# Weight and input loads in another order, sixteen output products moved into the last head, and the residual added by accumulating stores

**Trace summary.** The page is one execution under the profiler, slowest core; times in us unless marked ns, Lnnn a source line. Parts: engine busy times, 40 slices in busy tenths (PEclk is TensorE's granted clock), DMA queues, the critical chain, the costliest instruction groups (busy, mean ns, idle before and its releaser), DMA issues.

```text
span 1193.9 us, 18560 instructions; the slowest of 8 cores (1176.4 to 1193.9 us)
## 1 busy us (share of the span) xinstructions
PE 1069.4 (90%) x5416; PEld 504.6 (42%) x5416; DVE 750.8 (63%) x1557; ACT 541.2 (45%) x1110; POOL 160.6 (13%) x295
## 2 busy tenths in 40 slices
PE   0599997899999989999999989998987499999996
PEld 0354543444444444444444434443433144444442
DVE  0567768679879768778778769778867502221111
ACT  0455432467567467567567466556646400000000
POOL 2000000111211111111111111110111003111111
PEclk9999999989999999999999999999988799999998
DMA  9966342676967967967989896973794598965551
GB/s 171 249 211 214 113 116 90 105 149 149 186 144 151 154 135 150 188 148 141 187 165 166 171 176 111 185 189 92 160 198 110 129 327 181 269 194 163 158 147 71
DMA packets 229698, 194.36 MB, mean 163 GB/s; under 512 B 184664, under 2 KB 184792, under 8 KB 227552
## 3 DMA queue, kind: packets, MB, share of 16 engines
q1 hardware_dynamic: 202144, 108.18, 44.2%
q0 software_dynamic: 27456, 84.99, 28.1%
HBM read 125.45 MB, written 44.60 MB: 142 GB/s over the span
## 4 chain that ended last, share of the span: by engine, by line
PE 69%; DVE 11%; issue 8%; DMA 8%; ACT 2%; DVEq 0%; SPq 0%; ACTq 0%; POOLq 0%; POOL 0%
PE ps_j L684 13%; PE ps_t L684 12%; PE ps_s L811 9%; PE ps_t L788 5%; PE ps_s L770 5%; PE ps_j L811 5%; PE ps_t L811 5%; PE ps_s L771 4%; PE ps_s L684 3%; PE ps_j L788 3%; DVE nmx L1026 3%; PE ps_s L670 3%; DMA pt<-es 2%; DMA xt<-X 2%; DMA y_dram<-xy 2%
## 5 line engine op out<-in xcount | busy, mean ns | idle before, releaser
L1026 DVE TENSOR_REDUCE nmx<-ps_s 128x1 f32<-128x128 f32 (+15 forms) x128 | 164.9, 1288 | 69.6 <-PE ps_s L773 69.5
L1135 ACT ACTIVATE eg<-kpb,nmg,qp 128x128 bf16<-128x128 bf16 (+14 forms) x120 | 148.7, 1239 | 44.5 <-DVE es L1040 42.9
L770 PE MATMUL ps_s<-kT,qT 128*128 128x512 bf16 (+2 forms) x320 | 115.5, 361 | 32.9 <-ACT es L1148 31.0
L684 PE MATMUL ps_t<-xnT,qf 128*128 128x512 bf16 x512 | 118.0, 384 | 5.7 <-DMA qf<-tern 5.7
L684 PE MATMUL ps_j<-xnT,qf 128*128 128x512 bf16 x512 | 115.7, 379 | 0.0
L771 PE MATMUL ps_s<-kT,qT 128*128 128x512 bf16 (+2 forms) x320 | 112.4, 363 | 0.0
L684 PE MATMUL ps_j<-xnT,wq 128*128 128x512 bf16 x480 | 112.0, 388 | 0.0
L684 PE MATMUL ps_t<-xnT,wq 128*128 128x512 bf16 x480 | 111.1, 385 | 0.0
L1148 ACT ACTIVATE es<-ps_s,nmx 128x1024 bf16<-128x1024 f32 x64 | 71.3, 1114 | 84.0 <-DVE nmx L1026 84.0
L1040 DVE TENSOR_TENSOR es<-es,eg 128x128 bf16<-128x128 bf16 (+15 forms) x128 | 92.9, 726 | 14.0 <-DVE es L1037 0.9
L1153 ACT ACTIVATE es<-ps_s,nmx 128x128 bf16<-128x128 f32 (+3 forms) x64 | 47.3, 740 | 118.6 <-DVE nmx L1026 90.5
(11 more groups left out here) (182 smaller groups left out, 1682.4 us busy)
## 6 DMA issues: line engine op xcount, KB each, us to landing
xt<-X SPq DMA_DIRECT2D x16, 1024.0 KB, 7.1
xy<-XT SPq DMA_DIRECT2D x64, 256.0 KB, 4.9
y_dram<-xy POOLq DMA_DIRECT2D x64, 256.0 KB, 5.0
yb<-y_dram SPq DMA_DIRECT2D x64, 256.0 KB, 6.2
OUTT<-yb POOLq DMA_DIRECT2D x64, 256.0 KB, 4.3
wf<-WF POOLq DMA_DIRECT2D x26, 512.0 KB, 7.5
wq<-WQ POOLq DMA_DIRECT2D x32, 256.0 KB, 7.6
ao_dram<-ao POOLq DMA_DIRECT2D x64, 128.0 KB, 3.9
```

Of the source, the lines that this page charges most:

```text
L684: m = pe.matmul(o, weight(c), xnT[:, x:x + 512], start=c == 0, stop=c == NCH - 1)
L770: pe.matmul(o, q0, kT[:, k0:k0 + w], start=True, stop=False)
L1026: ve.reduce_max(nmx[s % 2][:], ps_s[:, b0:b0 + (s % NT + 1) * 128], AX.X, negate=True).then_inc(v_mx, 1)
L1135: ac.activation(e[:, 0:kl - 128], kpb[h % 2][:, 0:kl - 128], AF.Exp, bias=nmg[:, s:s + 1], scale=qp[:, s:s + 1], accum_out=sm[:, 3:4])
```

**Starting point.**

| what | value |
| --- | --- |
| median of 3 runs | 1201.38 us (1196.83 to 1203.33) |
| profiled execution | 1195.47 us |
| its span on the slowest core | 1193.9 us (cores 1176.4 to 1193.9) |
| TensorE matmuls busy | 1069.4 us (90%) |
| VectorE busy | 750.8 us (63%) |
| ScalarE busy | 541.2 us (45%) |
| moved by DMA | 194.36 MB, mean 163 GB/s |

**Computes.**

```python
# per core: x [2048, 2048] f32; H=8 heads, KVH=2, DH=256
xn = layernorm(x)
q, k, v = xn@Wq, xn@Wk, xn@Wv;  q, k = rope(q), rope(k)
a = softmax(causal(q k^T / 16)) @ v
qp, kp = q[..., :3]@dirs[h], k[..., :3]@dirs[h]
geo = softmax(causal(qp[:, None] * kp[None, :])) @ v
att = (a + head_scales * (geo - a)) @ Wo
tern = where(w > t, 1, where(w < -t, -1, 0))   # t = 0.7*mean|w| of the row
out = x + att + xn @ tern.T + bias
```

**Patch.** Three things are changed together. The first stage loads half a tile of x first, wv after it in quarters with a semaphore each, wk in four blocks of columns, and wq and the small constants later. In the last head the F products move two slots ahead, the Q products go to slots 4 and 5, and the quantization of the last ternary tile moves one slot ahead; from slot 11 on every slot carries one output product (five in the last head, eleven in slots behind it), their operands wo[0] and the attention rows of the early heads are fetched during the last head, and the attention rows of the last head are kept in SBUF. The rest of Wo is loaded one quarter per slot behind the last head. Finally, x^T is copied whole from DRAM to y_dram in the first stage; ScalarE copies an F product with its bias, and the store accumulates onto y_dram.

```diff
+E0 = NU - 5
+N_EARLY = 16
+NSLOT = NU + 11
...
+    if E0 <= s < E0 + N_EARLY:
+        return ("O", (s - E0) % 4, (s - E0) // 4)
     if s >= NU:
         return None
     h, qt, g, j = unit(s)
-    if qt < 2:
+    if h == H - 1:
+        if qt in (4, 5):
+            return ("Q", h, 3, qt - 4)
+        k = qt if qt < 4 else qt - 3 if 7 <= qt < 11 else None
+    elif qt < 2:
         return ("Q", h, 3, qt)
-    if h == H - 1:
-        k = qt - 2 if qt < 6 else qt - 3 if 7 <= qt < 11 else None
     elif g == 0:
...
-    if qt == 2:
+    if qt == (2 if h < H - 1 else 6):
...
+    if h == H - 1:
+        return (2 * h + 1, qt - 1) if qt <= 4 else None
...
-    return 2 * h + 1 if qt == 6 else 2 * h + 2 if qt == 14 and h < H - 1 else None
+    return 2 * h + 1 if qt == (6 if h < H - 1 else 5) else 2 * h + 2 if qt == 14 and h < H - 1 else None
+
+
+def kept(h, g):
+
+    return h == H - 1 or (g == 0 and h >= H // 2)
+
+
+def stores_before(h, g):
+
+    return len([m for m in range(4 * h + g) if not kept(m // 4, m % 4)])
 
...
-    ao_dram = nc.dram_tensor("ao_dram", [2 * H, 128, T], BF16, kind="Internal").ap()
+    ao_dram = nc.dram_tensor("ao_dram", [4, 128, 2 * H, 512], BF16, kind="Internal").ap()
...
+        aoT = over("aoT", 3 * NCH * 512, BF16, "xnT")
+        ao_first = [over("aoT0a", 8 * 512, BF16, "kT", 8192), over("aoT0b", 8 * 512, BF16, "vt")]
+
+        def ao_chunk(tb, c):
+
+            if tb == 0:
+                return ao_first[c // 8][:, (c % 8) * 512:(c % 8) * 512 + 512]
+            lo = ((tb - 1) * NCH + c) * 512
+            return aoT[:, lo:lo + 512]
+
         wo = [[over("wo0a", 4096, BF16, "wq"), over("wo0b", 4096, BF16, "wf")],
-              [over("wo1a", 4096, BF16, "kT", 8192), over("wo1b", 4096, BF16, "vt")],
+              [over("wo1a", 4096, BF16, "xnT", 49152), over("wo1b", 4096, BF16, "xnT", 57344)],
               [over("wo2a", 4096, BF16, "kT"), over("wo2b", 4096, BF16, "vt", 8192)],
               [over("wo3a", 4096, BF16, "pt"), over("wo3b", 4096, BF16, "pt", 8192)]]
         NYB = 10
         yb = [over(f"yb{k}", 512, F32, "es0", 2048 * k) for k in range(NYB)]
+        ye = [over("ye0", 512, F32, "raw0"), xy[1], xy[2], xy[3]]
...
-            for dst, src in ((ident, "ident"), (dirs, "dirs"), (maskS, "maskS"), (maskG, "maskG"),
-                             (hs, "HS"), (bias, "BIAS")):
-                sp.dma_start(out=dst[:], in_=ap[src][:]).then_inc(d_const, 16)
-
-            for tt in range(NT):
+            sp.dma_start(out=xt[0][:, 0:1024], in_=ap["X"][0:128, 0:1024]).then_inc(d_xh, 16)
+            sp.dma_start(out=xt[0][:, 1024:2048], in_=ap["X"][0:128, 1024:2048]).then_inc(d_xt[0], 16)
+            sp.dma_start(out=ident[:], in_=ap["ident"][:]).then_inc(d_id, 16)
+            for tt in range(1, NT):
+                if tt == 2:
+                    sp.wait_ge(d_wv[1], 16)
                 if tt >= 3:
                     sp.wait_ge(a_norm, tt - 2)
                 sp.dma_start(out=xt[tt % 3][:], in_=ap["X"][tt * 128:(tt + 1) * 128, :]
                              ).then_inc(d_xt[tt % 3], 16)
+                if tt == 8:
+                    for dst, src in ((dirs, "dirs"), (maskS, "maskS"), (hs, "HS"), (bias, "BIAS")):
+                        sp.dma_start(out=dst[:], in_=ap[src][:]).then_inc(d_const, 16)
                 if tt % 4 == 3:
                     sp.dma_start(out=cs[tt // 4][:], in_=ap["CS"][tt // 4]).then_inc(d_cs[tt // 4], 16)
...
+            def load_ye(k):
+
+                _, o, tb = E_LIST[k]
+                f = F_NO[("F", o, tb)]
+                if k == 0:
+                    sp.wait_ge(v_rp, 4 * len(ROPES))
+                elif k < 4:
+                    sp.wait_ge(d_y[k % NXY], 16 * len([n for n in range(len(F_LIST)) if n % NXY == k % NXY]))
+                else:
+                    sp.wait_ge(d_eo[k % 4], 16 * (k // 4))
+                sp.wait_ge(d_y[f % NXY], 16 * (f // NXY + 1))
+                sp.dma_start(out=ye[k % 4][:],
+                             in_=y_dram[o * 128:(o + 1) * 128, tb * 512:(tb + 1) * 512]
+                             ).then_inc(d_ye[k % 4], 16)
+
             for s in range(NU + 2):
                 if s >= 2:
                     turn_p(s - 2)
+                if s == NU - 7:
+                    load_ye(0)
+                if s >= NU - 5:
+                    load_ye(s - NU + 6)
...
-                key = main_job(s)
-                if key and key[0] == "F" and F_NO[key] + 1 < len(F_LIST):
-                    load_xT(F_NO[key] + 1)
-
-            sp.wait_ge(p_job, JOB[F_LIST[-1]] + 1)
-            for h in range(H):
-                for k in range(2):
-                    sp.wait_ge(d_ao[k], 16 * 4 * (h + 1))
-                sp.dma_start(out=aoT[:, 2 * h * T:(2 * h + 2) * T].rearrange("p (c t) -> p c t", c=2),
-                             in_=ao_dram[2 * h:2 * h + 2].rearrange("c p t -> p c t")).then_inc(d_aoT[h], 16)
-            for k in range(3):
-                sp.wait_ge(d_y[k], 16 * len([f for f in range(len(F_LIST)) if f % 3 == k]))
+
+            for k in range(8, N_EARLY):
+                load_ye(k)
 
             for k in range(4):
                 sp.wait_ge(d_pt[k], 16 * (NU // 4))
-            for n in range(64):
-                o, tb = n // 4, n % 4
+            for n in range(48):
+                o, tb = 4 + n // 4, n % 4
...
+            gp.wait_ge(d_xh, 16)
             for q in range(4):
                 gp.dma_start(out=wv[:, q * 2048:(q + 1) * 2048],
-                             in_=ap["WV"][:, q * 2048:(q + 1) * 2048]).then_inc(d_wv, 16)
+                             in_=ap["WV"][:, q * 2048:(q + 1) * 2048]).then_inc(d_wv[q], 16)
             for q in range(4):
-                gp.dma_start(out=wk[:, q * 2048:(q + 1) * 2048],
-                             in_=ap["WK"][:, q * 2048:(q + 1) * 2048]).then_inc(d_wk, 16)
+                gp.wait_ge(a_norm, 3 + q)
+                gp.dma_start(out=wk[:, q * 2048:(q + 1) * 2048], in_=ap["WK"][q]).then_inc(d_wk[q], 16)
...
             def store_y(k):
                 _, o, tb = F_LIST[k]
+                if tb == 0 and o % 4 == 0:
+                    gp.wait_ge(d_pre[o // 4], 16 * 4)
                 copied(gp, JOB[F_LIST[k]])
                 gp.dma_start(out=y_dram[o * 128:(o + 1) * 128, tb * 512:(tb + 1) * 512],
-                             in_=xy[k % 3][:]).then_inc(d_y[k % 3], 16)
-
-            for q in range(4):
-                load_wq(0, q)
-            gp.wait_ge(a_norm, 6)
+                             in_=xy[k % NXY][:], accum_op=ALU.add).then_inc(d_y[k % NXY], 16)
+
+            def load_heads(tb, part):
+
+                gp.wait_ge(p_job, JOB[("F", NCH - 1, tb - 1)] + 1)
+                for k in range(2):
+                    gp.wait_ge(d_ao[k], 16 * stores_before(H - 1, 0))
+                lo = ((tb - 1) * NCH + 7 * part) * 512
+                gp.dma_start(out=aoT[:, lo:lo + 7 * 512].rearrange("p (c t) -> p c t", t=512),
+                             in_=ao_dram[tb][:, 7 * part:7 * part + 7, :]).then_inc(d_aoA[tb], 16)
+
+            def store_early(k):
+
+                _, o, tb = E_LIST[k]
+                copied(gp, JOB[E_LIST[k]])
+                gp.dma_start(out=ap["OUTT"][o * 128:(o + 1) * 128, tb * 512:(tb + 1) * 512],
+                             in_=ye[k % 4][:]).then_inc(d_eo[k % 4], 16)
+
...
+            gp.wait_ge(a_norm, 9)
+            for q in range(2):
+                load_wq(0, q)
             store_tern(2)
             for q in range(2):
                 load_wf(6, q)
+            gp.wait_ge(a_norm, 12)
+            for q in range(2, 4):
+                load_wq(0, q)
...
+                if s >= 1 and main_job(s - 1) and main_job(s - 1)[0] == "O":
+                    store_early(E_NO[main_job(s - 1)])
                 for h, g, half in weighed(s):
+                    if kept(h, g):
+                        continue
                     copied(gp, JOB[("OV", h, g, half)])
-                    gp.dma_start(out=ao_dram[2 * h + half][:, g * 512:(g + 1) * 512],
+                    gp.dma_start(out=ao_dram[g][:, 2 * h + half, :],
                                  in_=ao[half][:]).then_inc(d_ao[half], 16)
+                if s >= NU:
+                    if s == NU:
+                        gp.wait_ge(p_job, JOB[("F", NCH - 1, 3)] + 1)
+                    if s == NU + 4:
+                        gp.wait_ge(p_s, NU)
+                        gp.wait_ge(p_job, JOB[("OV", H - 1, 3, 1)] + 1)
+                    load_wo(1 + (s - NU) // 4, (s - NU) % 4)
...
-                if h in (4, 5) and qt in (8, 11):
-
-                    gp.wait_ge(p_s, 4 * NT)
-                    gp.wait_ge(p_job, JOB[("OV", 3, 3, 1)] + 1)
-                    load_wo(1, 2 * (h - 4) + (qt == 11))
-                if h == H - 1 and qt in (3, 4):
-                    gp.wait_ge(p_job, JOB[("Q", h, 3, 1)] + 1)
+                if h == H // 2 and qt == 8:
+
+                    gp.wait_ge(p_s, H // 2 * NT)
```

(160 more changed lines are left out.)

51 lines of the change are left out of this document (18 added, 33 removed).

**Predicted.** TensorE was taken to bound the kernel almost everywhere, idle where data or the softmax chain keep it waiting. 12 + 5 + 18 + 2 - 8 + 4 = 33 us off 1201.4 gave about 1168 us, range 1148 to 1186.

**After the run.** New time over old: 1.0548, so slower.

The changed kernel takes 1264.71 us (1259.52 to 1270.22, 4 runs) where the kernel before took 1199.11 us beside it (1193.9 to 1203.33, 4 runs): a ratio of 1.0548, with a 95% interval from 1.0505 to 1.059. 1168 us were forecast.

The account below looks back on a forecast made before the run.

Parts of the forecast that it names:

- x^T is copied where DMA has room: First stage: the copy of x^T to y_dram was taken to fit where DMA has room; no time charged.
- 12 us forecast for the new order of loads: Start: ordered loads let transposes and products run beneath the loads, though not all idle time goes; 12 us gained.
- 18 us for seven output products in TensorE's idle time: 900 to 950 us: seven output products before the last weighing fill 18 of TensorE's 20.7 us idle.
- 2 us of clock: 900 to 950 us: a better clock than 0.86 and 0.82 gains about 2 us.
- 8 us for the loads of Wo: Behind the last slot: Wo and early-product loads need over 400 GB/s against 250 seen, early stores queue; 8 us charged.
- 5 us forecast for two query products ahead of the wait for it: Last head: two Q products go before the 7.63 us wait for the last ternary tile's transpose; 5 us gained.
- 4 us forecast: Middle: F copies leave VectorE for ScalarE, so the maximum ahead of the exponentials starts a little earlier; 4 us gained.
- The case named as the strongest for a slower kernel: Joined softmax: slow accumulating stores delay transposes 0.5 us in each of 128 slots, 64 us, giving 1232 us; slower: 0.04.

**Why the prediction was wrong.**

**The main cause of the measured slowdown is the copy of x^T from DRAM to y_dram**, which the prediction dismissed in half a sentence: "x^T is copied where DMA has room". With the copy and the accumulation left out (so that x is missing in the output) the kernel took 1181.91 and 1190.0 us, beside 1190.5 to 1207.57 us for the kernel before and 1264.71 us for the change; with only the accumulation left out, and the copy kept, it took 1246.41 us. So the copy alone costs 60.5 us of the kernel's time. By the medians over the cores it moves the first row maximum, which marks the end of the first stage, from 199.2 to 263.5 us. The prediction put this term at nothing, with no reason beyond the room. That step failed in three ways:

- The room was never compared with the volume. Before the change the DMA engines were 0.34 busy from 120 to 200 us. But the copy reads 16.8 MB and writes 16.8 MB; in the changed kernel it went on from 100 to 228 us, 131 GB/s in the mean, and from 190 to 220 us it filled the engines while it moved 4.72 MB, or 157 GB/s.
- It was taken to run beside the rest. But the second half of that stage needs DMA too. One tile of x took 27.55 us to land, which gave back the whole lead of the load order, and a pair of 0.5 MB weight loads took 68 us, behind packets of 64 KB that held a DMA engine for 6.0 us each. ScalarE runs its instructions in order, with the copying of the k products behind the row sum that needs these weights: it stood for 62.1 us, and from 190 to 220 us every engine with it.
- TensorE idled in that wait at a granted clock of 0.50, the 1.2 GHz level; the kernel before had 1.00, the 2.4 GHz level, from 120 to 200 us.

Two parts of this cost have to be kept apart. Where the DMA engines were busy already (0.79 to 0.88, in the heads), the volume is what costs: with twelve of the sixteen copies spread over the heads the kernel took 1298.0 and 1303.27 us, each copy of 1 MB cost 6.2 us, and packets of 8 KB in place of 64 KB changed nothing (heads 0 to 6 took 697.2 against 695.6 us). In the first stage the long packets made a large part of it, how large is open. Four copies left there and issued as rows of 8 KB cost 0.4 us in the median of the cores (199.6 against 199.2 with no copy), with 64 KB packets 14.6 us (213.8). With all sixteen in rows of 8 KB the awaited weights landed in 15.6 us instead of 68.2, and the first row maximum came at 241.7 us instead of 262.5; but there ScalarE, which issues the copies, stood in the issues for 42 to 61 us, against 9.5 to 11.9 with long packets. What sixteen copies in short packets would cost there if an engine issued them for which nothing waits was not measured.

The Trainium skill, page "DMA: Bandwidth & Descriptors", section "Queues, rings and completion order", says that each DMA engine goes round between its queues and changes only at packet borders; the landing of the weights, 68.2 us against 15.6, agrees with that rule. The copy's pace from 190 to 220 us, 157 GB/s with 64 KB packets and 146 with 8 KB ones, counts each byte once; read and written these are 314 and 292 GB/s of memory traffic on each of 8 cores at once. The Trainium skill, page "HBM Reference", section "Specifications (TRN2)", gives about 358 GB/s to each core when both cores of a pair stream, which lies not far above. But the DMA engines were full in both runs as well, and a run on one core alone, which would tell the two apart, was not made, so the memory as the bound of the copy is argued and not shown.

**The start: 12 us forecast for the new order of loads, 11.6 us won on TensorE and then lost to the copy.** The ordering did what was said. The v product of x's twelfth tile began at 116.16 us after the change; the one 11.6 us later before it, as these timelines show (start us, us, engine, line; before, then after):

```profile
127.74 3.62 PE L670 MATMUL ps_s<-wv,xnT 128*128 128x512 bf16 x16
```

```profile
116.16 3.62 PE L748 MATMUL ps_s<-wv,xnT 128*128 128x512 bf16 x16
135.27 5.27 PE L748 MATMUL ps_s<-wv,xnT 128*128 128x512 bf16 x16
```

The next product came 19 us later, behind the tile of x that the copy delayed, and the lead was gone. Without the copy the first row maximum was 8.0 us earlier than before (199.2 against 207.2), so of the 12 us 8.0 would have reached the heads.

**The last head and the part behind it: 18 us for seven output products in TensorE's idle time and 2 us of clock forecast, less 8 us for the loads of Wo; measured were a loss of 18.3 us and a gain of 5.2.** The products did move: from the final weighing to the end the kernel took 215.8 us instead of 243.4, in the median of the cores. Two waits took that and more. The first is in slots 11 to 15, which took 41.1 us instead of 25.8: the attention rows that the products need are loaded in the same slots, and the transposes that every slot waits for land late beside these loads, one of them after 21.54 us. With four of the six loads moved behind slot 127 these slots took 23.5 us, the last head fell from 107.4 to 91.9 us, and nothing was lost behind it. The prediction counted these loads nowhere. The second is behind the last row maximum: the final weighing, the last product with v, began 35.7 us after it instead of 13.5, since the transpose that it needs took 19.7 to 29.3 us to land, by core, where it had taken 4.4 to 4.9. With four of the loads of attention rows moved to this very place it was no longer (36.0 us). The loads of Wo are asked for at that time; if they are the cause, which no run isolates, the charge of 8 us was for the right thing and should have been some 22. Even with the rows moved, last head and rest together took 344.1 us against 346.0 before, a gain of 2 us.

**The last ternary tile's transpose: 5 us forecast for two query products ahead of the wait for it.** On the slowest cores the products' wait was 5.7 us before and 3.9 us after, so at most 1.8 us came of it.

**The middle: 4 us forecast, because the row maxima start earlier once VectorE no longer copies the F products.** Heads 0 to 6 went from 627.8 to 621.2 us, and the wait of the score matmuls for ScalarE's exponentials fell from 31.0 to 18.7 us, as was said. Without copy and accumulation the heads took 614.8 us, so moving the copy-out and dropping the 64 loads of x^T, which the prediction didn't count, were worth 13.0 us together, and accumulation gave 6 to 8 of them back.

**The other side.** The case named as the strongest for a slower kernel, 1232 us by accumulating stores that delay every transpose by 0.5 us, 64 us in all, had the right direction and the wrong cause. In heads 0 to 6 the accumulation is worth 8.0 us (a store took 6.0 us to land instead of 3.5), and in the whole kernel the two times, of which the second is one execution, differ by 18.3 us (1264.71 and 1246.41). What is left of the change with neither accumulation nor copy gives about 13 us (the middle of 1181.91 and 1190.0 against 1199.1, the mean of six executions of the kernel before), of 33 us forecast, and that kernel is also spared the loads of x^T. By these times the copy costs 60.5 us and the accumulation 18.3, less 13: the 65.6 us that were measured. That this adds up is no proof, as each step is measured from the one before it.

**What to carry to other kernels.**

A copy between two places in DRAM is paid twice in memory traffic, so set its volume against the measured rate of the stretch, not against the idle share of the DMA engines, and look at which in-order engine waits for a transfer in that stretch. Look at the length of its packets too: other queues' transfers came late behind packets of 64 KB, and in time behind packets of 8 KB. An engine that issues many short pieces can be held by the issuing itself, so issue them where nothing waits. Work pulled forward pulls its operands' loads forward too: charge them to the transposes and loads that already pace the slots they land in. Where DMA is busy already, cut the volume: here loading 16.8 MB of x^T in small pieces during the heads was cheaper than copying it and accumulating.

**What the runs showed that was not expected.**

- A contiguous copy of 1 MB between DRAM tensors went out as 16 packets of 64 KB, 6.0 us each. For the same 16.78 MB the copy's queue took 7.3% of the DMA engines' span so, 4.0% as rows of 8 KB, and 3.4% as pieces of 2 KB. All three copies began near 100 us, but the first ended at 228 us, the second at 240 and the third at 302, on the slowest cores: less time in packets did not make a faster copy.
- An issue is not free for the engine that makes it: with 2 KB pieces ScalarE stood about 10 us in each, and with rows of 8 KB 5 to 10 us once several copies were under way (35.23 us for the last five).
- Accumulating stores held GpSimd's queue longer too: a store of 256 KB took 887 ns to issue instead of the 621 of the same kernel with plain stores.
